# Group norm scale and shift applied to the image instead of the weights, with a new order of work around it, in a 16-image attention block

### What does this kernel compute?

```python
# x: (16, 512, 32, 32) float32; 32 groups; qkv_w: (1536, 512); proj_w: (512, 512)
hn  = (xg - mean) / sqrt(var + 1e-5) * gamma[c] + beta[c]      # group norm of each image
qkv = einsum('bchw,oc->bohw', hn, qkv_w) + qkv_b
q, k, v = split(qkv, 3)                                        # 512 channels, N = 1024 positions
attn = softmax(q @ k^T / sqrt(512))                            # 1024 x 1024 for each image
out = x + proj_w @ (attn @ v) + proj_b
```

### What does the change do?

Gamma and beta no longer go into the weights but into the scale and bias with which ScalarE normalises each image; they are scaled by a power of two. The small vectors (gamma, beta, biases) come in by one row layout and one TensorE transpose. Q and k bias sums are made as the weights arrive; the dot products of weights with beta are gone. The first image's input is loaded ahead of the projection and value weights, and its statistics are taken before A is reduced. The copies of A out of PSUM are ScalarE's. The high and low halves of A are made in two column halves, one for each row of T. The low half of B is made inside the first image. In every image, ScalarE's order between T and U and VectorE's order at the end of T differ. The core of the diff:

```diff
-        w_qkv = [w_k, w_q, w_v]
-        bias_cols = [slice(CT, 2 * CT), slice(0, CT), slice(2 * CT, 3 * CT)]
+        gam, bet, b_q, b_k, b_v, projb = [vcol[:, CT * i:CT * i + CT] for i in range(6)]
         at32 = tmp[:, 7:11, :]
         af = tmp[:, 0:4, :].rearrange("p a n -> p (a n)").rearrange("p (k s n) -> p k s n", k=2, n=CH)
-        w_pt = mid[:, 0:CT * C].rearrange("p (a n) -> p a n", a=CT)
-        bs = mid[:, CT * C:CT * C + 8 * BW].rearrange("p (k s n) -> p k s n", k=2, n=BW)
+        w_pt = w_k
+        bs = mid[:, 0:8 * BW].rearrange("p (k s n) -> p k s n", k=2, n=BW)
...
             for o in range(CT):
                 sp_eng.dma_start(w_k[:, o, :], w_parts[1][:, o, :]).then_inc(wqk_in[o], 16)
                 sp_eng.dma_start(w_q[:, o, :], w_parts[0][:, o, :]).then_inc(wqk_in[o], 16)
-            sp_eng.dma_start(w_p, proj_w.rearrange("(t p) c -> p t c", p=P)).then_inc(wp_in, 16)
             for c in range(CT):
                 sp_eng.dma_start(xs[:, c, :], x_d[0][:, c, :]).then_inc(x0_in[c], 16)
+            sp_eng.dma_start(w_p, proj_w.rearrange("(t p) c -> p t c", p=P)).then_inc(wp_in, 16)
             sp_eng.dma_start(w_v, w_parts[2]).then_inc(wv_in, 16)
 
...
-                                 bias=nb[:, t:t + 1], scale=rs[:, t:t + 1]).then_inc(xf_done, 1)
+                                 bias=nb[:, t:t + 1], scale=mv[:, t, 1:2]).then_inc(xf_done, 1)
...
-            act.wait_ge(consts, 4)
-            act.wait_ge(gamma_in, 32)
+            for t in range(CT):
+                act.wait_ge(set_full, t + 1)
+                a.activation(at32[:, t, :], bank[t % MB][:, :], ACT.Copy).then_inc(at_read, 1)
+            act.wait_ge(vec_ready, 1)
             for t in range(CT):
                 act.wait_ge(set_full, CT + t + 1)
                 a.activation(w_pt[:, t, :], bank[(CT + t) % MB][:, :], ACT.Copy).then_inc(wpt_read, 1)
+
+            def a_high(r):
+                w = slice(r * P, r * P + P)
+                for s, src in ((0, at32[:, 0:2, w]), (1, at32[:, 2:4, w]), (2, at32[:, 2:4, CH + r * P:CH + r * P + P])):
+                    a.activation(ah[:, :, s, w], src, ACT.Copy, scale=sc[:, 0:1]).then_inc(ah_done, 1)
+                a.activation(ah[:, :, 3:NP, w], af[:, :, :, w], ACT.Copy, scale=sc[:, 0:1]).then_inc(ah_done, 1)
+
+            act.wait_ge(a_sums, 5)
+            a_high(0)
             act.wait_ge(rs_ready, 1)
             x_norm(b0, 0)
             x_norm(b0, 1)
-            act.wait_ge(a_sums, 4)
-            for s, src in ((slice(0, 1), at32[:, 0:2, 0:CH]), (slice(1, 2), at32[:, 2:4, 0:CH]),
-                           (slice(2, 3), at32[:, 2:4, CH:C])):
-                a.activation(ah[:, :, s, :].rearrange("p k s n -> p k (s n)"), src, ACT.Copy,
-                             scale=sc[:, 0:1]).then_inc(ah_done, 1)
-            a.activation(ah[:, :, 3:NP, :].rearrange("p k s n -> p k (s n)"), af.rearrange("p k s n -> p k (s n)"),
-                         ACT.Copy, scale=sc[:, 0:1]).then_inc(ah_done, 1)
             x_high(b0, 0, 0)
             x_high(b0, 1, 0)
+            a_high(1)
             x_high(b0, 0, 1)
             x_high(b0, 1, 1)
             for t in range(CT):
                 act.wait_ge(set_full, 2 * CT + t + 1)
-                a.activation(bt32[:, t, :, 0:CH], bank[(2 * CT + t) % MB][:, :].rearrange("p (i n) -> p i n", i=2), ACT.Copy,
-                             scale=gam[:, t:t + 1]).then_inc(bt_read, 1)
-            act.wait_ge(b_sums, 7)
+                a.activation(bt32[:, t, :, 0:CH], bank[(2 * CT + 2 + t) % MB][:, :].rearrange("p (i n) -> p i n", i=2),
+                             ACT.Copy).then_inc(bt_read, 1)
+            act.wait_ge(b_sums, 6)
...
                 t_first(b, 1)
                 t_high(b, 0, 1)
                 t_c11(b, 1)
+                u_first(b, 0)
                 t_high(b, 1, 0)
-                u_first(b, 0)
                 u_c11(b, 0)
                 u_first(b, 1)
-                t_high(b, 1, 1)
                 u_high(b, 0)
                 u_c11(b, 1)
+                t_high(b, 1, 1)
                 u_first(b, 2)
...
+                v.tensor_tensor(mv[:, :, 1], rs[:, :], gamx[:, :], ALU.mult).then_inc(stat_step, 1)
+                wait(dve, stat_step, STATS, bn, 10 + 3 * NEWTON)
+                v.scalar_tensor_tensor(out=nt[:, :], in0=mg[:, :], scalar=-1.0, in1=mv[:, :, 1],
+                                       op0=ALU.mult, op1=ALU.mult).then_inc(stat_step, 1)
                 wait(dve, stat_step, STATS, bn, STATS)
-                v.scalar_tensor_tensor(out=nb[:, :], in0=mg[:, :], scalar=-1.0, in1=rs[:, :],
-                                       op0=ALU.mult, op1=ALU.mult).then_inc(rs_ready, 1)
+                v.tensor_tensor(nb[:, :], nt[:, :], betx[:, :], ALU.add).then_inc(rs_ready, 1)
...
+            def tile_sum(dst, w, bias, o):
+
+                if o == 0:
+                    return v.tensor_scalar(dst, w[:, 0, :], bias[:, 0:1], None, ALU.mult)
+                return v.scalar_tensor_tensor(out=dst, in0=w[:, o, :], scalar=bias[:, o:o + 1], in1=dst,
+                                              op0=ALU.mult, op1=ALU.add)
...
-            dve.wait_ge(beta_in, 32)
-            bias_dots(1)
-            tile_sums(vec[:, 0, :], w_qkv[0], 1, vec_ready)
-            bias_dots(0)
-            dve.wait_ge(gamma_in, 32)
+            dve.wait_ge(vcol_full, 1)
+            link(v.tensor_copy(vcol[:, :], ps_vc))
+            link(v.tensor_reduce(gm[:, 0:1], gam, axis=AX.X, op=ALU.max, apply_absolute_value=True))
+            v.tensor_reduce(gm[:, 1:2], bet, axis=AX.X, op=ALU.max, apply_absolute_value=True).then_inc(gm_ready, 1)
+            for o in range(CT):
+                dve.wait_ge(wqk_in[o], 32)
+                ins0 = tile_sum(vec[:, 0, :], w_k, b_q, o)
+                ins1 = tile_sum(vec[:, 1, :], w_q, b_k, o)
+                if o < CT - 1:
+                    ins0.then_inc(set_step, 1)
+                    ins1.then_inc(set_step, 1)
+                    steps[0] += 2
+                    dve.wait_ge(set_step, steps[0])
+                else:
+                    ins0.then_inc(vec_ready, 1)
+                    ins1.then_inc(vec_ready, 1)
+            link(v.tensor_tensor(prod[:, :], b_q, b_k, ALU.mult))
+            v.tensor_reduce(prod1[:, :], prod[:, :], axis=AX.X, op=ALU.add).then_inc(vec_ready, 1)
+            dve.wait_ge(gmax, 1)
+            link(v.scalar_tensor_tensor(out=s1[:, 3:4], in0=gmr[:, 1:2], scalar=1.0 / SIGMA, in1=gmr[:, 0:1],
+                                        op0=ALU.mult, op1=ALU.add))
+            link(v.tensor_scalar(s0[:, 3:4], s1[:, 3:4], 1e-30, None, ALU.max))
+            powers(slice(3, 4), s0[:, 3:4], X_TOP)
+            link(v.tensor_scalar(gamx[:, :], gam, sc[:, 3:4], None, ALU.mult))
+            link(v.tensor_scalar(betx[:, :], bet, sc[:, 3:4], None, ALU.mult))
+            link(v.tensor_scalar(sg[:, 0:1], si[:, 3:4], si[:, 3:4], SCALE / FT, ALU.mult, ALU.mult))
+            for i in range(2 * CT):
+                stats(b0, i)
+            norm_a(b0)
             for t in range(CT):
-                dve.wait_ge(set_full, t + 1)
-                v.scalar_tensor_tensor(out=at32[:, t, :], in0=bank[t % MB][:, :], scalar=gam[:, t:t + 1],
-                                       in1=gam_row, op0=ALU.mult, op1=ALU.mult).then_inc(at_read, 1)
-            dve.wait_ge(at_read, CT)
-            link(v.tensor_reduce(am[:, 0:1], at32, axis=AX.XY, op=ALU.max, apply_absolute_value=True))
+                dve.wait_ge(at_read, t + 1)
+                v.tensor_reduce(am4[:, t:t + 1], at32[:, t, :], axis=AX.X, op=ALU.max,
+                                apply_absolute_value=True).then_inc(a_max, 1)
             dve.wait_ge(vec_full, 1)
-            link(v.tensor_tensor(ta[:, :], ps_va[:, 0:CT], gam[:, :], ALU.mult))
-            v.tensor_reduce(am[:, 1:2], ta[:, :], axis=AX.X, op=ALU.max, apply_absolute_value=True).then_inc(am_ready, 1)
+            wait(dve, stat_pe, 2, b0, 1)
+            link(v.tensor_copy(gw[:, :], ps_va[:, CT:2 * CT]))
+            link(v.tensor_scalar(k2[:, :], ps_va[:, 2 * CT:2 * CT + 1], SCALE, None, ALU.mult))
+            link(v.tensor_scalar(ta[:, :], ps_va[:, 0:CT], sc[:, 3:4], None, ALU.mult))
+            norm_b(b0)
+            link(v.tensor_reduce(am[:, 1:2], ta[:, :], axis=AX.X, op=ALU.max, apply_absolute_value=True))
+            dve.wait_ge(a_max, CT)
+            v.tensor_reduce(am[:, 0:1], am4[:, :], axis=AX.X, op=ALU.max).then_inc(am_ready, 1)
             l11, l12, l21, l22 = (at32[:, 0:2, 0:CH], at32[:, 2:4, 0:CH], at32[:, 0:2, CH:C], at32[:, 2:4, CH:C])
...
             powers(slice(0, 1), s0[:, 0:1], W_TOP)
-            v.tensor_scalar(esc[:, :], si[:, 0:1], SCALE / FT, None, ALU.mult)
+            dve.wait_ge(a_sums, 4)
             v.tensor_scalar(ta[:, :], ta[:, :], sc[:, 0:1], None, ALU.mult).then_inc(a_sums, 1)
-            for i in range(2 * CT):
-                stats(b0, i)
-            norm_a(b0)
-            norm_b(b0)
```

(171 more changed lines are left out.)

9 lines of the change are left out of this document (3 added, 6 removed).

### What did one profiled run look like?

One profiled execution on the slowest core, in us unless ns is written; L12 is line 12 of the kernel. 1 busy time (PEld: TensorE's weight loads), 2 busy tenths in 40 slices (PEclk: granted clock), 3 DMA queues, 4 the chain that ended last, 5 costly groups with the idle time before them and its releaser, 6 DMA issues.

```text
span 2011.9 us, 25586 instructions
## 1 busy us (share of the span) xinstructions
PE 1892.0 (94%) x9962; PEld 979.1 (49%) x9962; DVE 1294.9 (64%) x2441; ACT 870.7 (43%) x1106; POOL 612.5 (30%) x397
## 2 busy tenths in 40 slices
PE   6299999999999999999999999999999999999999
PEld 3154544545445454544545454454544545454454
DVE  5777575766747577575757757576674757757563
ACT  0445353543525445362444535354352544536252
POOL 0243314334232343313234331433423134331320
PEclk9599999999999999999999999999999999999999
DMA  4105234152532515244241523415253250624324
GB/s 136 42 22 121 90 64 147 22 116 74 100 110 49 145 25 123 80 72 138 37 112 63 121 90 63 147 22 117 73 100 110 49 145 24 123 79 76 92 41 106
DMA packets 353689, 174.18 MB, mean 87 GB/s; under 512 B 277536, under 2 KB 343072, under 8 KB 353568
## 3 DMA queue, kind: packets, MB, share of 16 engines
q1 hardware_dynamic: 351200, 172.02, 34.4%
q10 hardware_dynamic: 2368, 0.53, 0.2%
HBM read 71.84 MB, written 33.55 MB: 52 GB/s over the span
## 4 chain that ended last, share of the span: by engine, by line
PE 75%; DVE 12%; POOL 5%; ACT 3%; issue 3%; DMA 0%; DVEq 0%; SPq 0%; ACTq 0%; POOLq 0%
PE bank L893 25%; PE bank L895 24%; PE bank L894 24%; DVE mid L648 3%; DVE st L543 2%; POOL tmp L302 2%; ACT top L394 2%; DVE top L622 1%; DVE hb L654 1%; ACT top L391 1%; POOL tmp L301 1%; POOL tmp L306 1%; POOL tmp L304 1%; PE bank L977 1%; PE bank L997 1%
## 5 line engine op out<-in xcount | busy, mean ns | idle before, releaser
L895 PE MATMUL bank<-pth,uu 128*128 128x512 f16 x1024 | 388.1, 379 | 0.0
L894 PE MATMUL bank<-ptl,uu 128*128 128x512 f16 x1024 | 388.1, 379 | 0.0
L893 PE MATMUL bank<-pth,uu 128*128 128x512 f16 x1024 | 388.1, 379 | 0.0
L893 PE MATMUL bank<-xh,top 128*128 128x512 f16 x896 | 339.7, 379 | 0.8
L895 PE MATMUL bank<-xh,top 128*128 128x512 f16 x896 | 339.6, 379 | 0.0
L894 PE MATMUL bank<-xl,top 128*128 128x512 f16 x896 | 339.6, 379 | 0.0
L893 PE MATMUL bank<-bh,xh 128*128 128x257 f16 x896 | 245.3, 274 | 62.6 <-ACT mid L400 41.3
L317 POOL TENSOR_TENSOR top<-top 128x512 f32<-128x512 f32 x32 | 63.8, 1995 | 647.4 <-ACT top L362 647.4
L895 PE MATMUL bank<-bh,xl 128*128 128x257 f16 x896 | 244.4, 273 | 0.0
L894 PE MATMUL bank<-bl,xh 128*128 128x257 f16 x896 | 244.2, 273 | 0.0
L709 DVE SCALAR_TENSOR_TENSOR ob<-bank,cu,ob 128x512 f32<-128x512 f32 x128 | 95.3, 745 | 177.8 <-PE bank L895 177.8
(11 more groups left out here) (144 smaller groups left out, 2717.0 us busy)
## 6 DMA issues: line engine op xcount, KB each, us to landing
ob<-in_x SPq DMA_DIRECT2D x128, 256.0 KB, 3.9
out<-ob SPq DMA_DIRECT2D x128, 256.0 KB, 2.5
xs<-in_x SPq DMA_DIRECT2D x15, 2048.0 KB, 8.4
pth<-in_L_conv_qkv_w SPq DMA_DIRECT2D x8, 256.0 KB, 7.3
xs<-in_x SPq DMA_DIRECT2D x4, 512.0 KB, 11.7
pth<-mid SPq DMA_TRANSPOSE x128, 3.3
ptl<-mid SPq DMA_TRANSPOSE x128, 3.3
ptl<-in_L_conv_proj_w SPq DMA_DIRECT2D x1, 1024.0 KB, 10.4
```

Of the source, the lines that this page charges most:

```text
L893: mm(dst, wh, mh, start=(start and k == 0), stop=False, skip_group_check=True)
L894: mm(dst, wh, ml, start=False, stop=False, skip_group_check=True)
L895: ins = mm(dst, wl, mh, start=False, stop=(stop and k == n - 1), skip_group_check=True)
```

### What were the times without the change?

| | |
|---|---|
| median of 3 runs | 2014.83 us |
| profiled execution | 2013.65 us, span 2011.9 us |
| TensorE busy | 1892.0 us, 94% |
| VectorE busy | 1294.9 us, 64% |
| ScalarE busy | 870.7 us, 43% |
| GpSimd busy | 612.5 us, 30% |
| mean granted TensorE clock | 0.986 |
| chain that ended last | TensorE 75%, VectorE 12%, GpSimd 5%, ScalarE 3%, issue 3% |

### What happened to the run time?

Run time went down by 3.1%.

The kernel after took 1952.7 us (1952.19 to 1953.34, four runs) against 2014.69 us before: ratio 0.9692, interval [0.9676, 0.9709], so 62.0 us faster. The profiled executions' spans are 1951.4 and 2011.9 us, 60.5 us apart.

What follows compares the result with a forecast made beforehand. The prediction saw two places that matter, TensorE's waits at the 16 hand-overs from T to U and the once-run weight preparation. 2014.8 less 33 and 22 gave about 1960 us, range 1946 to 1976.

Steps and rivals of the forecast that it cites:

- The 2.6 us wait at the hand-over vanishes: From T to U, 16 times: TensorE's 2.6 us wait for ScalarE's first eviction of U should vanish.
- T's later high half will be done just in time: ScalarE's T high half, behind U's second pair, still done when VectorE wants it; if late by 4 us an image, 64 us added.
- 1.7 us of wait an image remain: Inside U: 0.7 us at the first pair's last product and 1.0 us in the next two pairs, instead of 3.8 us.
- The gain of 33 us in the loop: Hand-over from T to U: 2.1 us less wait an image, about 33 us in all.
- three 0.2 us operations: New bookkeeping in each image: three operations of 0.2 us, off the path.
- The scale is ready 13 us sooner: Weight preparation: with image statistics moved ahead of weights and third weight product, the scale is ready about 13 us sooner.
- The dot products and sums give 9 us: Weight preparation: dot products and sums leave VectorE's queue ahead of T, about 9 us more.
- The shorter A split gives another 4 us: Weight preparation: the shorter split of A ahead of T gives another 4 us.
- B's low half costs 4 us: First image: B's low half, 4.3 us of VectorE, stands between parts of T and holds U; charged 4 us.
- T's resumption: First image: the eviction that lets T resume, at 99.92 us before, should come some 26 us sooner.
- The once-only gain: Weight preparation, run once: a gain of 22 us after the 4 us charge for B's low half.

### Why was the prediction right, and where its terms were off?

The main cause of the 62 us is two independent gains. In each of 16 images the U stage became 2.1 us shorter (23.1 to 21.0 us, 33.3 us in all), through the order of the work between T and U: ScalarE copies U's first product out ahead of T's high half and makes T's last high half only behind U's second pair, and VectorE does its 2.29 us split of T behind T's last two parts. And the first U started 27.0 us sooner, through the changed weight preparation. The new order between T and U alone, put on the kernel before, took 1979.22 us against 2013.6, 34.4 us less, and left the first U at 114.8 us.

**"The 2.6 us wait at the hand-over vanishes" was right, and either of the two moves does it.** The prediction put it down to ScalarE's copy of U's first product moved ahead of T's high half, together with VectorE's split moved behind T's last parts. The 41.3 us of waits for that copy did go. Either move removes them: with both of ScalarE's moves taken back, the wait for the copy stayed at 0.2 us, and with VectorE's split alone put back, there was no such wait either, and the kernel took 1973.36 us. Nor does the early copy gain anything by itself while T's last high half stands ahead of U's second pair: without both of ScalarE's moves the kernel took 1978.97 us, with the early copy and without the late high half 1979.53. What the early copy is worth beside a late high half was not run. ScalarE's high half had waited for a VectorE part, and VectorE now runs that part ahead of the split.

**"T's later high half will be done just in time" was right, and treated too lightly.** The prediction saw in it a risk and no gain. It is the move without which most of the gain is lost: taken back alone, it costs 26.8 us. Once U no longer stands still at its start, U's second pair asks ScalarE for its copy while GpSimd still works on T's sums, and with the high half queued ahead of that copy, ScalarE stood idle for 3.37 us.

**"1.7 us of wait an image remain" was nearly right:** 30.5 us, 1.9 an image, all for VectorE's parts of U. The gain of 33 us in the loop was measured as 33.3 in the U stages. The "three 0.2 us operations" of new bookkeeping per image are two more than before (three where one stood), and cost nothing: T, S and O kept their lengths.

**"The scale is ready 13 us sooner" was too small:** 17.1 us (49.59 to 32.51 us, the ends of the last step). With the first image's statistics alone put back to their old place, the scale came 11.6 us later and the kernel took 1965.22 us. The other 5.5 us came with the kernel's other changes to the preparation. In that run the scale still waited for the third weight product, as before, and this product started 4.2 us sooner (25.78 against 30.00 us) and took 1.7 us less (13.97 against 15.67 us, at a granted clock of 1.00 against 0.89); 0.4 us went back in the steps behind it. Of the 4.2 us, the traces of the kernels before and after show 3.3 us at the start: the first weight product starts at 5.52 us instead of 8.83. Each 256 KB of weights landed in a median of 4.8 us instead of 7.3; in the same change the small vectors ceased to come one value at a time. The queue's line of the page of the kernel before:

```profile
q10 hardware_dynamic: 2368, 0.53, 0.2%
```

and of the kernel after:

```profile
q10 hardware_dynamic: 48, 0.01, 0.0%
```

(packets, MB, share of 16 engines). The Trainium skill's page "DMA: Bandwidth & Descriptors", section "Rules for kernel authors", has a strided last dim lower to one descriptor per element and advises a contiguous one; the fall from 2368 packets to 48 agrees. That the packets, and not the 0.5 MB of broadcasts that went with them, delayed the weights is argued, not run.

**"The dot products and sums give 9 us" was too small.** They were only the end of the 35.4 us for which TensorE waited ahead of T in the kernel before, most of which was the image's scale and the splits. Between the end of the image's split and the first T stood 12.8 us before (73.4 to 86.25), and 0.1 us now (55.82 to 55.88). VectorE's 9 us were counted; the nine small matmuls behind them, 82.4 to 86.25, which now are out of T's way too, were not.

**"The shorter A split gives another 4 us" is the step that failed.** VectorE now makes only half of A's low part ahead of the first T. From the scale to the end of the image's split the kernel before needed 23.8 us (49.59 to 73.42) and the kernel after 23.3 (32.51 to 55.82): half a microsecond. The image's split did start sooner, 9.1 us behind the scale instead of 15.0 (41.60 and 64.54): VectorE's part of A ahead of it is shorter, and ScalarE now makes A's first high half ahead of the normalisation, for which VectorE had stood idle 6.6 us. It did so although a bias sum that stood behind the image's split now stands ahead of it, for 6.5 us, which the prediction left out:

```profile
35.14 1.50 DVE L726 TENSOR_SCALAR vec<-pth,vcol 128x512 f32<-128x512 f32 x1
36.67 5.01 DVE L727 SCALAR_TENSOR_TENSOR vec<-pth,vcol,vec 128x512 f32<-128x512 f32 x3
```

But the image's split then took 14.2 us instead of 8.9. The prediction took VectorE for the bound of this stretch. In the kernel after it is GpSimd's eight sums, 16.5 us of them, then ScalarE's high half, then VectorE's last low part; this is the chain of waits there (start us, us, what):

```profile
35.07 1.29 POOL top L317
...
48.37 3.20 POOL top L323
...
51.59 1.92 ACT xh L372
```

With A's split put whole ahead of the image's again, VectorE had more to do ahead of T and the sums took only 11.9 us; the first T started at the same time within 0.2 us once the run's own lead of 0.84 us is taken off, and the kernel took 1951.18 us.

The three terms sum to the 30.4 us by which the first T came sooner: 17.1 for the scale, 0.5 for the splits and 12.8 for what stood behind them.

**"B's low half costs 4 us" was too much.** VectorE now makes it between parts of the first T, where it can hold the first U. T's resumption moved by 28.7 us (99.92 to 71.20) where 26 were forecast, and the first U by 27.0, so 1.7 us were given back, with TensorE waiting 2.6 us for B's split. The once-only gain was 27 us instead of 22. This and the terms above, mostly too small, are why the time came out at 1952.7 us, 7 us under the 1960 us of the forecast.

### What carries over to other kernels?

When a wait on a queue is removed by reordering, look at what stood behind it on the same in-order engine: the work that now comes due earlier may sit behind an instruction whose own input has not moved, and that second move can be worth most of the gain, here 26.8 of 33 us. Where two orders must agree, take each back alone before crediting one of them. In a start-up stretch, follow the chain of waits through every engine before pricing a shorter instruction: here VectorE's next split started 5.9 us sooner and T only half a microsecond, because GpSimd's sums beside it then took longer and ended last.

### What did the runs show of the hardware?

Operations of GpSimd and VectorE that ran side by side took longer, and which of the two paid depended on what VectorE ran. In the kernel after, GpSimd's later sums ran beside VectorE's split of the image, whose operations take 2 to 3 us each:

```profile
42.89 2.66 POOL L319 TENSOR_TENSOR top<-top 128x512 f32<-128x512 f32 x1
45.63 2.66 POOL L321 TENSOR_TENSOR top<-top 128x512 f32<-128x512 f32 x1
48.37 3.19 POOL L323 TENSOR_TENSOR top<-top 128x512 f32<-128x512 f32 x1
```

In the run with A's split whole ahead of the image's, the same three sums ran beside A's split, whose operations are shorter:

```profile
42.04 1.34 POOL L319 TENSOR_TENSOR top<-top 128x512 f32<-128x512 f32 x1
43.45 1.33 POOL L321 TENSOR_TENSOR top<-top 128x512 f32<-128x512 f32 x1
44.86 1.32 POOL L323 TENSOR_TENSOR top<-top 128x512 f32<-128x512 f32 x1
```

The first group took at least twice as long. In the second it was VectorE that paid: three operations of A's split took 4.31 us there, and three of the same form took 1.28 us (at 32.62 in the kernel after) while GpSimd stood idle. The Trainium skill's page "SBUF — State Buffer", section "SBUF: two separate sides", describes a port pair shared by VectorE and GpSimd that one instruction holds until its end, also when VectorE reads two inputs from SBUF and GpSimd reads SBUF. Both groups agree with that as far as they go: one operation of A's split grew from 0.43 to 1.44 us, by 1.0, a good part of the 1.3 us of one sum, and a sum grew from 1.27 to 2.66 us, by 1.4, a good part of one operation of the image's split (8.83 us for three). Who held what, no row shows.

In the kernel after, the granted clock fell for a while after each of TensorE's three waits in the first image: behind 9.8 and 7.4 us the matmuls of T (128x512) took 0.61 to 0.64 us, from 55.88 to 61 and from 71.20 to 74.6, where the same form takes 0.38 us later; behind 2.6 us the first matmuls of U (88.73 to 91.7) took 0.40 to 0.42 us, where the same form takes 0.27 us later. The stretches by granted clock (start and end us, busy time of the engines, clock, DMA share, GB/s):

```profile
75.00:86.00 11.00, 11.00 (x52) 4.82 (x50) 8.49 (x9) 3.48 (x3) 6.51 (x4) 1.00 0.00 0
89.00:92.00 3.00, 3.00 (x16) 2.11 (x15) 3.00 (x3) 1.76 (x2) 0.00 (x0) 0.52 0.02 5
92.00:106.00 14.00, 13.13 (x118) 11.16 (x117) 10.86 (x20) 5.82 (x10) 12.26 (x8) 1.00 0.00 1
```

So 0.52 is the lower level, 1.2 GHz, for nearly all of 89 to 92, after the stretch of full clock at 2.4 GHz in which TensorE was busy throughout until 86.1. In the later images no such fall is in the record, with U's waits at 0.8 us and less. The length of the wait alone does not decide it: the kernel before waited 2.5 us inside its first U (118.5 to 121.0), and up to 2.7 us in each later one, and kept the full clock:

```profile
118.00:121.00 3.00, 0.54 (x5) 0.23 (x3) 1.76 (x3) 1.76 (x2) 1.10 (x1) 1.00 0.00 0
121.00:127.00 6.00, 5.88 (x52) 4.99 (x53) 5.08 (x8) 2.78 (x4) 3.88 (x4) 1.00 0.00 0
```
